# Narrow attention: GpSimd scales the probabilities, row sums lead VectorE's step, both projection products ahead of the wait

## The edit

In the narrow attention the product of the probabilities with the reciprocal row sums goes from VectorE to GpSimd, which does it between its two preparations of step b + 2. VectorE's body begins with the row sums of b, then comes the softmax of b + 1. ScalarE moves the values ahead of the exponentials of b + 1. TensorE issues both products of the projection before it waits for the turned rows.

```diff
@@ -1719,13 +1719,19 @@
         def twice(b, half):
             pool.tensor_copy(xb[half][:], bc(c.xn_feat[:, :, S * b:S * (b + 1)], 2, 2)).then_inc(x_twice, 1)
 
+        def scale_probs(b, half):
+            pool.wait_ge(inv_done, b + 1)
+            pool.tensor_tensor(probs[half][:], probs[half][:], bc(row_sum[:, half, :], 2, S), ALU.mult)\
+                .then_inc(probs_ready, 1)
+
         def body(b, half):
-            if b + 2 >= B:
-                return
-            pool.wait_ge(scores_done, b + 1)
-            diagonal(b + 2, half)
-            pool.wait_ge(v_done, b + 1)
-            twice(b + 2, half)
+            if b + 2 < B:
+                pool.wait_ge(scores_done, b + 1)
+                diagonal(b + 2, half)
+            scale_probs(b, half)
+            if b + 2 < B:
+                pool.wait_ge(v_done, b + 1)
+                twice(b + 2, half)
 
         for b in range(2):
             diagonal(b, b)
@@ -1745,12 +1751,10 @@
                                     k_all[rows, m, S * b:S * (b + 1)], start=True, stop=True)
             ins.then_inc(scores_done, 1)
 
-        def project_v(b, half, before_last=lambda: None):
+        def project_v(b, half):
             pe.wait_ge(x_twice, b + 1)
             wait_free(pe, v_moved, b)
             for k in range(DC):
-                if k == DC - 1:
-                    before_last()
                 ins = pe.matmul(c.psum[:, V_BANK, 0:D], xb[half][:, k, :, :].rearrange("p a s -> p (a s)"),
                                 v_w[:, k, :], start=(k == 0), stop=(k == DC - 1))
             ins.then_inc(v_done, 1)
@@ -1786,7 +1790,8 @@
                 project_v(b, half)
             else:
                 turn(b - 1, 1 - half)
-                project_v(b, half, before_last=lambda: values_ready(b - 1))
+                project_v(b, half)
+                values_ready(b - 1)
                 values(b - 1, 1 - half)
 
         if start:
@@ -1828,9 +1833,9 @@
         def body(b, half):
             if b:
                 move_turned(b - 1)
+            move_v(b, half)
             if b + 1 < B:
                 exps(b + 1, 1 - half)
-            move_v(b, half)
             if b:
                 other_head(b - 1)
 
@@ -1863,9 +1868,6 @@
             dve.tensor_reduce(row_sum[:, half, :], probs[half][:], AX.X, ALU.add).then_inc(sum_done, 1)
             dve.wait_ge(sum_done, b + 1)
             dve.reciprocal(row_sum[:, half, :], row_sum[:, half, :]).then_inc(inv_done, 1)
-            dve.wait_ge(inv_done, b + 1)
-            dve.tensor_tensor(probs[half][:], probs[half][:], bc(row_sum[:, half, :], 2, S), ALU.mult)\
-               .then_inc(probs_ready, 1)
 
         def move_o(b):
             src = c.psum[:, O_BANK:O_BANK + DC, 0:P].rearrange("p m (h q) -> p m h q", h=2)
@@ -1874,9 +1876,9 @@
                                      o_half[:], ALU.mult, ALU.add).then_inc(o_moved, 1)
 
         def body(b, half):
+            normalize(b, half)
             if b + 1 < B:
                 softmax(b + 1, 1 - half)
-            normalize(b, half)
             if b:
                 move_o(b - 1)
```

## What the kernel has to compute

```python
b, s, h = hidden_states.shape      # 16, 64, 256
q = (hidden_states @ Wq + bq).reshape(b, s, 16, 16).transpose(0, 2, 1, 3)   # k and v likewise
scores = jnp.einsum('bhqd,bhkd->bhqk', q, k) / jnp.sqrt(16)
mod = jax.nn.sigmoid(hidden_states @ cg_W + cg_b + (cons_vec @ am_W + am_b))
scores = scores * mod.transpose(0, 2, 1)[..., None]
probs = jax.nn.softmax(scores, axis=-1)
ctx = jnp.einsum('bhqk,bhkd->bhqd', probs, v).transpose(0, 2, 1, 3).reshape(b, s, h)
```

## The kernel as it stood

| | |
|---|---|
| median of 3 runs | 798.1 us (795.49 to 799.11) |
| the profiled execution | 795.12 us, its span 793.3 us |
| mean granted clock of TensorE | 0.992 |
| busy over the span | TensorE 91%, VectorE 67%, ScalarE 51%, GpSimd 34% |
| busy from 586 to 638 us (52 us of narrow attention) | TensorE 41.13, VectorE 48.78, ScalarE 31.62, GpSimd 15.86 us |

### Profiler output for the unedited kernel

How to read it: one execution, slowest core, us unless ns; L and a number is a source line. 1 busy time by engine, 2 the same in 40 slices (tenths; PEclk the granted TensorE clock), 3 DMA queues, 4 the chain that set the end, 5 groups by cost and what they waited for, 6 DMA issues and landing times.

```text
span 793.3 us, 19448 instructions
## 1 busy us (share of the span) xinstructions
PE 725.1 (91%) x7676; PEld 534.0 (67%) x7678; DVE 532.5 (67%) x1193; ACT 404.0 (51%) x1030; POOL 271.1 (34%) x333
## 2 busy tenths in 40 slices
PE   9899999999999997999888999989988889998997
PEld 4688888757877786856755667666455454656786
DVE  4487877734665553599964888886859945257666
ACT  3467866543333332065666777774346653344553
POOL 4647778172211410040025556621023201500451
PEclk9899999999999999999999999999999999999999
DMA  5321113021000201011301111340000000000011
GB/s 169 120 69 29 28 43 135 1 67 47 26 25 25 83 2 55 1 41 57 116 14 28 43 42 42 108 141 1 1 1 2 2 1 2 21 2 2 27 33 53
DMA packets 26050, 33.74 MB, mean 43 GB/s; under 512 B 3809, under 2 KB 17265, under 8 KB 25970
## 3 DMA queue, kind: packets, MB, share of 16 engines
q1 hardware_dynamic: 25970, 32.63, 13.4%
HBM read 31.55 MB, written 1.05 MB: 41 GB/s over the span
## 4 chain that ended last, share of the span: by engine, by line
PE 62%; DVE 15%; ACT 15%; issue 4%; POOL 2%; DMA 1%; DVEq 0%; SPq 0%; ACTq 0%; POOLq 0%
ACT L1p L980 8%; PE psum L1341 6%; PE psum L72 5%; PE psum L73 4%; PE psum L74 4%; PE psum L1312 4%; PE psum L413 4%; PE psum L517 3%; PE psum L892 3%; PE psum L882 3%; PE psum L2016 3%; PE psum L905 2%; PE psum L1326 2%; PE psum L1367 2%; DVE L1nm L1014 2%
## 5 line engine op out<-in xcount | busy, mean ns | idle before, releaser
L980 ACT ACTIVATE L0p<-psum,L0nm 128x256 f32<-128x256 f32 x128 | 59.0, 473 | 43.5 <-DVE L0nm L1014 43.5
L980 ACT ACTIVATE L1p<-psum,L1nm 128x256 f32<-128x256 f32 x128 | 59.0, 473 | 32.2 <-DVE L1nm L1014 32.2
L1014 DVE TENSOR_REDUCE L1nm<-psum 128x1 f32<-128x256 f32 (+1 forms) x96 | 42.9, 503 | 6.4 <-PE psum L882 6.3
L1535 DVE TENSOR_REDUCE a_nm<-psum 128x8 f32<-128x512 f32 x16 | 11.0, 686 | 53.3 <-PE psum L1375 53.3
L1014 DVE TENSOR_REDUCE L0nm<-psum 128x1 f32<-128x256 f32 (+1 forms) x96 | 42.9, 502 | 1.9 <-PE psum L882 1.9
L2599 DVE SCALAR_TENSOR_TENSOR x_tok<-psum,m_prob,x_tok 128x256 f32<-128x256 f32 x64 | 26.9, 474 | 13.1 <-PE psum L74 13.1
L1266 POOL TENSOR_TENSOR a_w_high<-ahead_ctx,ones 128x512 fp32r<-128x512 f32 x7 | 9.1, 1294 | 75.1 <-DMA ahead_ctx<-in_L_attn_pos 75.1
L1341 PEld LDWEIGHTS psum<-ahead_ctx,a_xp 128*128 128x128 f32 x256 | 29.2, 192 | 6.3 <-issue 3.2
L892 PE MATMUL psum<-identity,L0p 128*128 128x128 f32 x256 | 33.2, 273 | 0.0
L892 PE MATMUL psum<-identity,L1p 128*128 128x128 f32 x256 | 33.2, 273 | 0.0
L80 PE MATMUL psum<-ones_bf 128*128 128x512 bf16 x130 | 31.9, 401 | 1.0 <-POOL ones_bf L164 1.0
(11 more groups left out here) (353 smaller groups left out, 2249.1 us busy)
## 6 DMA issues: line engine op xcount, KB each, us to landing
L0ctx<-in_ctx SPq DMA_DIRECT2D x16, 256.0 KB, 2.6
ahead_ctx<-in_ctx SPq DMA_DIRECT2D x16, 256.0 KB, 2.7
L1ctx<-in_ctx SPq DMA_DIRECT2D x16, 256.0 KB, 2.6
ahead_ctx<-in_L_attn_w SPq DMA_DIRECT2D x8, 385.5 KB, 3.0
f_raw<-in_w_t SPq DMA_DIRECT2D x8, 256.0 KB, 3.3
x_tok<-in_x SPq DMA_DIRECT2D x2, 512.0 KB, 4.6
a_wo<-in_L_attn_out_kernel SPq DMA_DIRECT2D x1, 1024.0 KB, 7.0
m_up_raw<-in_L_ffn_W SPq DMA_DIRECT2D x8, 128.0 KB, 2.3
```

The costliest lines, as they stand in the source:

```text
L980: ins = act.activation(probs[slot][:, i, :], c.psum[:, i, 0:NKV], ACT.Exp, bias=neg_max[:, slot, i:i + 1], accum_out=row_sum[:, slot, i:i ...
L1014: dve.tensor_reduce(neg_max[:, n % 2, low:high], c.psum[:, low:high, 0:NKV], AX.X, ALU.max, negate=True).then_inc(max_done, 1)
```

## Measured

Slower: a run takes 0.61% more time than it did.

The changed kernel takes 801.74 us (median of 20 runs, 796.12 to 805.31) against 795.73 us for the kernel before (20 runs, 793.07 to 801.78). The ratio is 1.0061, 95% interval 1.0039 to 1.0082: slower by 0.6%, or 4.9 us; the two medians lie 6.0 us apart, the two means 5.0. The profiled execution took 801.16 us, its span is 799.0 us; before it was 793.3 us.

The account below looks back on a forecast made before the run. VectorE was taken to bound the narrow attention, and its new order to close a serial loop: +8.8 us between row sums, first row sums about 0.7 earlier, tail even, so +8.1 us, 806.0 us, range 802.5 to 810.0.

Parts of the forecast that it names:

- this loop: Narrow attention: row sums of b+1 wait, through move_o, other_head, exponentials and shift, for row sums of b; everything serial, 3.93 us.
- way to the other side: ScalarE's other head not waiting behind the exponentials: step about 3.0 us, time about 793.5 us; faster given 0.05.
- the term of 3.93 us for a step: Narrow attention's serial step: 0.68 + 0.20 + 0.68 + 0.69 + 0.63 + 0.70 + 0.35 us, from the records.
- First to last row sums: Narrow attention: one step of about 3.0 and 14 of 3.93 make 58.1 us against 49.3, +8.8.
- First row sums earlier: Start of the narrow attention: about 0.7 us earlier, as the shift of step 1 no longer precedes them.
- Tail: End of the narrow attention: slower scaling but a shorter turn, together even.
- GpSimd's price: Scaling of 128x512 on GpSimd: about 1.3 us, with a whole step for it, off the new path.
- VectorE bounds the stage: Narrow attention before the change: VectorE's operations run back to back, 15 steps of 3.29 us each.

## Afterwards

### Why the direction was right and the size too large

**Main cause.** The kernel became 0.6% slower (ratio 1.0061, 1.0039 to 1.0082) because VectorE's new order closes a loop through two engines. Row sums of b + 1 stand behind the move of outputs of b - 1, which waits for ScalarE's other head, which runs behind the exponential of b + 1, which waits for VectorE's shift, which stands behind the row sums of b. A step takes 3.75 us instead of 3.41. The chain of the kernel before repeats every 6.82 us, which are two steps:

```profile
607.10 0.60 DVE n_rs L1863
607.96 0.97 DVE n_p L1867
608.98 0.67 PE psum L1762 x4
...
611.51 0.71 ACT n_oh L1824 x2
612.60 0.61 DVE n_nm L1851
...
613.92 0.60 DVE n_rs L1863
```

From the first to the last row sums it was 6.1 us more. 13 steps were 0.34 us longer each, 4.4 us together; the last one took 3.75 us instead of 1.91, since before it had no softmax in it and now the loop stood ahead of it; the first was 0.2 us shorter. With the first row sums 0.8 us earlier and the tail 0.1 shorter the stage grew by 5.1 us. Old order back on VectorE, all else as changed: level with before (0.9987, 0.9967 to 1.0006). New order on VectorE, nothing else changed: 2.95% slower and 4.79 us a step. The other two parts of the change, ScalarE's earlier copy of the values and TensorE's earlier second product, were not run alone. Under VectorE's old order they and the scaling on GpSimd together made no loss; under the new order without them the copy of the values stood in the loop, with 0.36 of the 4.79 us.

**What was right.** The prediction named this loop with its members in order, and said that scaling on GpSimd and the second projection product lie off it. With the scaling done twice, 1.04 us more in each step, the row sums kept their 55.4 us; with the other head done twice, the step grew from 3.75 to 4.34 us. The prediction's way to the other side, the other head ahead of the exponentials, gave a step of 3.11 us where it had said about 3.0, and 0.9978 of the time before. The prediction had VectorE's 2.6 us of work and TensorE set this step. VectorE's work did not: the row sums waited 0.17 us for the exponential in nearly every step, and VectorE was busy 34.13 of 45 us.

**The step that failed** is the term of 3.93 us for a step, with the sentence that "the small gaps and overlaps of the records about cancel". They do not. Start to start the trace has row sums 0.71, reciprocal 0.12, maxima 0.67, shift 0.73, exponential 0.53, other head 0.72, move of outputs 0.27: 3.75. Three of the seven come out 0.08 to 0.10 shorter than their records (0.20, 0.63, 0.35): each time the next instruction in the engine's list did not need their result and started before their record ended. Where the next one waits for the result, the start is 0.03 to 0.04 later than the record. The sum is 0.18 us too long, over 14 steps 2.5 us. Two of the three overlaps could be read before: the exponential at 610.54 was followed by the copy of the values 0.54 us later, and the move of outputs by the row maxima at 609.11, 0.26 us later.

```profile
608.85 0.34 DVE L1873 SCALAR_TENSOR_TENSOR o_feat<-psum,half_rows,n_oh 128x128 f32<-128x128 f32 x1
...
611.08 0.37 ACT L1813 ACTIVATE n_v<-psum 128x256 f32<-128x256 f32 x1
```

Only the reciprocal's could not, as the old list had the scaling behind it, which waited for its result.

**The rest of the sum.** First to last row sums: predicted 8.8 us more, measured 6.1. First row sums earlier: predicted 0.7, measured 0.8. Tail: even, measured 0.1 shorter. So 8.1 was predicted and 5.1 measured in the stage, 4.9 by the ratio. The base of the sum was the median of three runs, 798.1 us, and that of twenty is 795.73; the predicted 806.0 is 1.3% above the latter, and the measured 801.74 fell just under the range of 802.5 to 810.0. The base had its part in that: from 795.73 us the same sum gives 803.8.

**GpSimd's price.** Priced at about 1.3 us by a product of the same size with another output type, it took 1.04 us. The Trainium skill, in "GPSIMD Engine Reference", section "Elementwise — side-by-side cycle accounting", has about 2.6 cycles for each element of a two-input operation; 512 of them at the 1.2 GHz that the section reckons with give an estimate of 1.1 us, and the trace agrees within 0.07. It changed nothing, as the scaling was done 0.9 us before TensorE began the turn.

**Where the relief of VectorE went.** From 590 to 635 us it was busy 28.74 instead of 42.37 us; it then waited 1.29 us a step for the other head. That VectorE bounds the stage, as the prediction began, was only half of it: in each 6.82 us of the chain shown above, the turn, its copy, the second product, the values and the other head, from 608.98 to 612.2, took 3.2 us beside VectorE's equally full list. Even without the closed loop the relief was worth little: with the old VectorE order another loop, shift, row sums, scaling, turn and next shift, kept the step at 3.46 us.

**Was it the clock?** TensorE's granted clock was 1.00 from 590 to 635 us in the profiles of both kernels, so the longer step is not made by it. Nor does the loop follow the clock: with the new order alone on the kernel before each step took 4.79 us from 594.6 us on, and with the other head done twice 4.34 us from 598.4 us on, while the clock of 5 us stretches went between 0.50 and 1.00. Over whole runs the time of each kernel goes with the mean clock: the changed kernel's runs go from 796.1 us at 0.996 to 805.3 at 0.985, and 17 runs of the kernel before, taken with its variants, from 792.4 at 0.996 to 799.3 at 0.987. At equal mean clock the changed kernel's are 3.0 us longer in the mean at 0.996, 3.1 at 0.991, 5.1 at 0.989 and 4.2 at 0.987, from two to four runs of each. How much of the 4.9 us is clock stays open; that most is not is shown by the stage itself, 5.1 us longer at a clock of 1.00.

### What to carry to other kernels

When an engine's list is reordered, walk the new list once around: for each wait, ask which engine serves it, what stands ahead of that service in its own list, and whether it leads back to an instruction ahead of the wait. A loop that comes back within one step is the least that the step can take, however idle the engines are. Price it by start-to-start distances, and take a pair without a dependence between them shorter than the record (here by 0.08 to 0.10 us). A relieved engine helps only if it was not waiting, or about to wait, for something that stands behind its own earlier result: here one swap in ScalarE's list made the changed kernel 0.8% faster, while the scaling's 0.8 us a step, taken off VectorE with its old order kept, were worth nothing.

### What the hardware showed besides

In the kernel before, VectorE's scaling and GpSimd's product for the queries ran at the same time in most steps, and the one that started second took longer:

```profile
607.77 0.61 POOL L1716 TENSOR_TENSOR n_qd<-q_feat,pair_rows 128x256 f32<-128x256 f32 x1
...
607.96 0.96 DVE L1867 TENSOR_TENSOR n_p<-n_p,n_rs 128x512 f32<-128x512 f32 x1
...
611.37 0.69 DVE L1867 TENSOR_TENSOR n_p<-n_p,n_rs 128x512 f32<-128x512 f32 x1
611.45 1.09 POOL L1716 TENSOR_TENSOR n_qd<-q_feat,pair_rows 128x256 f32<-128x256 f32 x1
```

The scaling took 0.69 us alone, 0.69 to 0.73 first and 0.93 to 0.97 second; the product took 0.61 first and 1.06 to 1.09 second. After the change the product takes 0.61 to 0.62 in every step, with VectorE idle beside nearly all of it, and the scaling on GpSimd 1.042 to 1.045 in all 16 steps, in all but the last beside VectorE's maxima and shift, which read PSUM. By the Trainium skill, "SBUF — State Buffer", section "Who interferes with whom", a VectorE instruction with two SBUF inputs contends with a GpSimd instruction that reads SBUF, and one with at most one such input does not, outside the two-port modes. Both halves agree with the trace.

The kernel after left TensorE waiting in the tail, and the clock fell for the first work behind it. The fence is from the kernel after, in the columns of the busy times:

```profile
645.00:650.00 5.00, 4.42 (x83) 2.87 (x84) 2.54 (x5) 1.86 (x4) 0.00 (x0) 0.66 0.01 3
```

At the mean clock of 0.66, between the levels of 1.2 and 2.4 GHz, the 64 score products of the next stage took 1.77 us instead of 1.16. Ahead of it TensorE had waited 1.40 us for the last scaling and 0.69 us for the last copy of turned rows. The Trainium skill, "TensorE: Matmul & The Clock Gate", section "A second HAM failure mode: psum-queue depth-cycling", tells of a kernel in which short idle times between groups of matmuls made the clock swing between its two levels. Two runs agree: the new order alone on the kernel before had a granted clock of 0.65 from 590 to 635 us, with waits of TensorE of up to 1.8 us, and the changed kernel with the other head done twice 0.77. The changed kernel itself did not swing there: it kept 1.00 with a wait of 1.24 us in each step of 3.75.
